# Query rows in an order in which each transpose reads 128 neighbouring floats

**Trace summary.** How to read it: one execution, slowest core, us unless ns; L and a number is a source line. 1 busy time by engine, 2 the same in 40 slices (tenths; PEclk the granted TensorE clock), 3 DMA queues, 4 the chain that set the end, 5 groups by cost and what they waited for, 6 DMA issues and landing times.

```text
span 390.5 us, 10659 instructions
## 1 busy us (share of the span) xinstructions
PE 323.6 (83%) x2058; PEld 253.8 (65%) x2059; DVE 282.6 (72%) x1232; ACT 265.4 (68%) x721; POOL 234.8 (60%) x327
## 2 busy tenths in 40 slices
PE   1999999999959999999823649988889998899960
PEld 0676666666636666766312438988889888898860
DVE  6588999889948989998488614544444676877775
ACT  1468888888847989888656116766667776776750
POOL 2523334777763777766677964666676656666671
PEclk9989999999988999999965858999999999999995
DMA  8579941387771877721112154665666869777544
GB/s 242 156 221 341 339 135 46 111 242 240 238 215 54 245 243 244 226 74 56 54 45 99 48 159 127 172 179 160 185 178 206 278 215 290 250 223 226 162 123 163
DMA packets 52356, 70.42 MB, mean 180 GB/s; under 512 B 9683, under 2 KB 42846, under 8 KB 52320
## 3 DMA queue, kind: packets, MB, share of 16 engines
q1 hardware_dynamic: 44688, 52.99, 46.8%
q0 software_dynamic: 7632, 17.07, 12.1%
HBM read 35.80 MB, written 36.18 MB: 184 GB/s over the span
## 4 chain that ended last, share of the span: by engine, by line
PE 53%; issue 16%; DVE 12%; POOL 12%; DMA 4%; ACT 2%; POOLq 1%; DVEq 1%; SPq 0%; ACTq 0%
PE ps L647 16%; PE ps L640 7%; POOL slots L1211 7%; PE ps L527 5%; PE ps L502 3%; PE ps L550 3%; PE ps L537 3%; PE ps L662 3%; PE ps L665 3%; DVE qrow L748 3%; PE ps L663 3%; PE ps L652 3%; DMA cst<-const 2%; PE ps L559 2%; POOL x L338 1%
## 5 line engine op out<-in xcount | busy, mean ns | idle before, releaser
L1274 POOL DMA_INDIRECT results<-probs,dest x95 | 93.6, 985 | 57.1 <-DVE hit L974 31.3
L748 DVE TENSOR_REDUCE qrow<-ps 128x4 fp32r<-128x512 f32 x128 | 87.5, 685 | 11.5 <-PE ps L527 7.6
L1064 ACT ACTIVATE probs<-ps 128x512 f32<-128x512 f32 x128 | 75.9, 608 | 17.7 <-PE ps L537 16.9
L1211 POOL DMA_INDIRECT slots<-slotrow,pos x64 | 69.2, 1082 | 27.2 <-issue 15.1
L647 PE MATMUL ps<-guw,probs 128*128 x380 | 79.6, 333 | 0.1
L985 DVE TENSOR_TENSOR probs<-probs,ps 128x96 f32<-128x96 f32 x95 | 24.1, 254 | 53.9 <-ACT probs L1139 52.5
L527 PE MATMUL ps<-scoring 128*128 128x512 f32 x128 | 60.1, 470 | 3.4 <-DVE qrow L748 2.8
L647 PEld LDWEIGHTS ps<-guw,probs 128*128 128x128 f32 x380 | 61.1, 195 | 0.5 <-issue 0.5
L640 PE MATMUL ps<-cst,krows 128*128 128x128 f32 x190 | 38.3, 285 | 21.0 <-issue 11.8
L1155 ACT COPY probs<-ps 128x256 f32<-128x256 f32 x95 | 35.9, 377 | 27.3 <-PE ps L640 27.1
L537 PE MATMUL ps<-scoring 128*128 128x512 f32 x128 | 52.0, 408 | 0.2
(11 more groups left out here) (123 smaller groups left out, 662.7 us busy)
## 6 DMA issues: line engine op xcount, KB each, us to landing
krows<-slots SPq DMA_DIRECT2D x95, 132.0 KB
slots<-cst SPq DMA_DIRECT2D x16, 528.0 KB, 3.4
qrow<-results SPq DMA_DIRECT2D x15, 512.0 KB, 3.9
guw<-gate_up SPq DMA_DIRECT2D x16, 384.0 KB, 5.0
slots<-cst SPq DMA_DIRECT2D x4, 1056.0 KB, 11.5
dw<-down SPq DMA_DIRECT2D x8, 384.0 KB, 6.6
krows<-ctx_k SPq DMA_DIRECT2D x4, 512.0 KB, 4.4
x<-x_in_dram SPq DMA_DIRECT2D x4, 512.0 KB, 4.9
```

The source lines that it names most:

```text
L748: nc.vector.reduce_max(qrow[:, b.slot, q * QUAD:(q + 1) * QUAD, 3, 0, g], max_ps[u % 2].rearrange("p (j t) -> p j t", t=S), AX).then_inc(m ...
L1064: nc.scalar.activation(probs[:, h, :], exp_ps[h % 2], ACT.Exp, scale=SCALE).then_inc(exp_taken, 1)
L1211: nc.gpsimd.indirect_dma_start(slots, bass.IndirectOffsetOnAxis(pos[:, b.slot, k:k + 1], 0), slotrow[:, b.slot, :], None).then_inc(scatter ...
L1274: nc.gpsimd.indirect_dma_start(results, bass.IndirectOffsetOnAxis(dest[:, t.slot:t.slot + 1], 0), yout[:, t.slot, :], None, bounds_check=N ...
```

**Starting point.**

| What | Value |
|---|---|
| Time, median of 3 runs | 392.27 us (391.44 to 394.67) |
| Span of the profiled execution | 390.5 us |
| PE busy | 323.6 us (83%) |
| PEld busy | 253.8 us (65%) |
| DVE busy | 282.6 us (72%) |
| ACT busy | 265.4 us (68%) |
| POOL busy | 234.8 us (60%) |
| Chain that ended last | PE 53%, issue 16%, DVE 12%, POOL 12%, DMA 4%, ACT 2% |
| DMA, mean over the span | 180 GB/s |

**Task.**

```python
# x: (16, 128, 256), ctx: (16, 128, 64); 32 query heads of 8 features, 8 key heads, groups of G=4
def xattn(q, k, v):                       # k = v = ctx
    qh = q.reshape(b, s, KVH, G, D).transpose(0, 2, 3, 1, 4)
    kh = k.reshape(b, s, KVH, D).transpose(0, 2, 1, 3)
    vh = v.reshape(b, s, KVH, D).transpose(0, 2, 1, 3)
    attn = softmax(einsum('bkgsd,bktd->bkgst', qh, kh) / sqrt(D))
    out = einsum('bkgst,bktd->bkgsd', attn, vh)
    return out.transpose(0, 3, 1, 2, 4).reshape(b, s, E)

x = x + xattn(layernorm(x), ctx, ctx)
h = layernorm(x)                          # 2048 rows of 256
rw, sel = top_k(softmax(h @ router_w.T), 4);  rw = rw / sum(rw)
out = x + sum over the 4 chosen of 32 experts of
          rw * ((silu(h @ gate_w.T) * (h @ up_w.T)) @ down_w.T)
```

**Modification.**

`qrow` had the order (key head, part, feature, group), so that the 128 floats that one transpose reads of a row lay 4 floats apart. They now lie in the order (half, group, key head of the half, part, feature), and each transpose reads 128 neighbours. The features of `x` are needed in the matching order: the host hands over a second copy of `x`, `x_by_group`, and SyncE loads 128 KB of it for each batch into `xn`. ScalarE normalises `xn` in place, where it used to read `x2` and write `xn` in a permuted order.

```diff
-        qrow = sb("qrow", [P, UNROLL, KVH, 4, D, G], F32R)
+        qrow = sb("qrow", [P, UNROLL, NQ, G, QUAD, 4, D], F32R)
...
+            def load_query_rows(b):
+
+                if not b.first:
+                    sp.wait_ge(query_p.sem, query_p.at("low", b.plus(-UNROLL)))
+                alone(sp)
+                sp.dma_start(xn[:, b.slot, :], x_by_group[b.one(), :, :].rearrange("o s h -> (o s) h")).then_inc(xq_in[b.slot], 16)
...
             load_keys(0)
             load_x(0)
+            load_query_rows(Idx(0, 0))
             sp.dma_start(cst[:, :], const).then_inc(const_in, 16)
             sp.dma_start(rt[:, :, :], router_t).then_inc(router_in, 16)
+            for k in range(1, UNROLL):
+                load_query_rows(Idx(0, k))
             load_x(1)
...
             def prepare(b):
+                load_query_rows(b)
                 diagonal(b)
                 blank_more(b)
...
             def transpose_q(b, q, done):
 
                 for g in range(G):
-                    src = qrow[:, b.slot, q * QUAD:(q + 1) * QUAD, :, :, g].rearrange("p j n d -> p (j n d)")
+                    src = qrow[:, b.slot, q, g, :, :, :].rearrange("p j n d -> p (j n d)")
                     last = nc.tensor.transpose(qt_ps[q][:, g * S:(g + 1) * S].bitcast(F32R), src, identr[:, :])
...
-                nc.vector.reduce_max(qrow[:, b.slot, q * QUAD:(q + 1) * QUAD, 3, 0, g], max_ps[u % 2].rearrange("p (j t) -> p j t", t=S),
+                nc.vector.reduce_max(qrow[:, b.slot, q, g, :, 3, 0], max_ps[u % 2].rearrange("p (j t) -> p j t", t=S),
...
-                if live(b.plus(-UNROLL)):
-                    alone(act)
-                    act.wait_ge(query_p.sem, query_p.at("low", b.plus(-UNROLL)))
                 alone(act)
-                to = xn[:, b.slot, :].rearrange("p (h d g) -> p h g d", h=KVH, d=D)
-                nc.scalar.activation(to, row_of(x2, b).rearrange("p (h g d) -> p h g d", h=KVH, d=D), ACT.Identity, bias=shift1[:, b.one()],
+                act.wait_ge(xq_in[b.slot], b.turns(16, 16))
+                alone(act)
+                nc.scalar.activation(xn[:, b.slot, :], xn[:, b.slot, :], ACT.Identity, bias=shift1[:, b.one()],
                                      scale=rstd1[:, b.one()]).then_inc(query_a.sem, 1)
...
-                src = xn[:, b.slot, :].rearrange("p (h n) -> p h n", h=KVH).unsqueeze(2).broadcast_to([P, KVH, 2, G * D])
-                nc.scalar.copy(qrow[:, b.slot, :, 0:2, :, :].rearrange("p h n d g -> p h n (d g)"), src).then_inc(query_a.sem, 1)
+                src = xn[:, b.slot, :].rearrange("p (r d) -> p r d", d=D).unsqueeze(2).broadcast_to([P, QH, 2, D])
+                nc.scalar.copy(qrow[:, b.slot, :, :, :, 0:2, :].rearrange("p q g j n d -> p (q g j) n d"), src).then_inc(query_a.sem, 1)
...
-                heads = xn[:, b.slot, :].rearrange("p (h n) -> p h n", h=KVH)
-                part = [qrow[:, b.slot, :, n, :, :].rearrange("p h d g -> p h (d g)") for n in range(3)]
+                heads = xn[:, b.slot, :].rearrange("p (r d) -> p r d", d=D)
+                part = [qrow[:, b.slot, :, :, :, n, :].rearrange("p q g j d -> p (q g j) d") for n in range(3)]
                 nc.gpsimd.tensor_tensor(part[2], heads, part[0].bitcast(F32), ALU.subtract).then_inc(query_p.sem, 1)
-                nc.gpsimd.memset(qrow[:, b.slot, :, 3, 0, :].bitcast(F32), 0.0).then_inc(query_p.sem, 1)
+                nc.gpsimd.memset(qrow[:, b.slot, :, :, :, 3, 0].rearrange("p q g j -> p (q g j)").bitcast(F32), 0.0).then_inc(query_p.sem, 1)
...
+        "x_by_group": np.ascontiguousarray(x.reshape(B, S, NQ, QUAD, G, D).transpose(0, 1, 2, 4, 3, 5)).reshape(B, S, H),
```

More of the change, by code:

```diff
@@ L149, in pipeline, with xattn_moe @@
         body(Idx(0, k, n))
-def xattn_moe(nc, x, ctx_rows, ctx_k, const, router_t, gate_up, down, out):
+def xattn_moe(nc, x, x_by_group, ctx_rows, ctx_k, const, router_t, gate_up, down, out):
     with ExitStack() as stack:
@@ L231, in xattn_moe @@
         hidt = sb("hidt", [I, 2, 2, P], F32R)
-        res = qrow[:, :, :, :, :, :].rearrange("p u h n d g -> p (u h n d g)").bitcast(F32).rearrange(
+        res = qrow[:, :, :, :, :, :, :].rearrange("p u q g j n d -> p (u q g j n d)").bitcast(F32).rearrange(
             "p (u k h) -> p u k h", u=UNROLL, k=TOP_K)
@@ L256, in xattn_moe @@
         k_in = [sem(f"k_in{c}") for c in chunks]
+        xq_in = [sem(f"xq_in{r}") for r in range(UNROLL)]
         router_in, weights_in = sem("router_in"), sem("weights_in")
@@ L1165, in _ @@
             nc.gpsimd.memset(neghalf[:, :], -0.5).then_inc(zeroed_p, 1)
-            nc.gpsimd.memset(qrow[:, :, :, 3, :, :].rearrange("p u h d g -> p (u h) (d g)").bitcast(F32), 0.0).then_inc(zeroed_p, 1)
+            nc.gpsimd.memset(qrow[:, :, :, :, :, 3, :].rearrange("p u q g j d -> p (u q g j) d").bitcast(F32), 0.0).then_inc(zeroed_p, 1)
             nc.gpsimd.memset(vals[:, :, :, D].rearrange("p u h -> p (u h)"), 1.0).then_inc(zeroed_p, 1)
```

**Predicted.** The attention stage was taken as bound by a chain of waits mostly over TensorE, with the query transposes on it. Terms -3.5 - 0.3 + 0.7 gave about -3 us: 389.2 us, between 385 and 394.5.

**Outcome.** New time over old: 1.0456, so slower.

| What | Before | Changed |
|---|---|---|
| Time, median | 392.15 us | 408.94 us |
| Ratio | | 1.0456, 95% interval 1.0413 to 1.0498 |
| Span of the profiled execution | 390.5 us | 406.8 us |

A forecast was written before the change was run, and what follows sets the result against it.

The forecast's parts named there:

- What the change speeds up: Attention stage: query transposes' weight load falls from 202 ns towards 144 ns, ScalarE's normalising from 844 to about 595 ns.
- What that is worth: Attention stage: about 3.5 us gained from the query transposes on the chain and 0.3 us from ScalarE's normalising.
- the 0.3 us: ScalarE's normalising: 4 us saved in all, but counted as 0.3 us because ScalarE has only 2% of the chain.
- the reading of the chain: Query transposes on TensorE: 0.03 to 0.12 us for each of 64 groups on the chain, counted as about 3.5 us.
- What the change adds at the start: Kernel start: 128 KB and one issue ahead of the constants cost 0.7 us at 180 GB/s, paid once.
- The other loads should come ahead of need: SyncE's loads of query rows after the first: they arrive before ScalarE wants them, so no cost was counted.
- The rival: Last 8 batches: rows land late behind 1.7 MB, 1.5 us lost per turn, some 401 us; slower by over 1%: 0.17.

**Why the prediction was wrong.**

The main cause: the added loads of the rows of batches 4 and 5 are issued behind 6.2 MB of blank pages in SyncE's list, and ScalarE, whose list is in order too, stands still for them. In the changed kernel it waited 15.96 us for the rows of batch 4, and the time rose by 16.8 us. With the same loads added to the old layout the kernel took 408.6 us; with the rows of batches 4 and 5 moved ahead of the blank pages it took 392.64 us, and the kernel before took 391.2 us beside these. So what was forecast as a gain of about 3 us became a loss, because the other loads were taken to come ahead of need and their wait was put at nothing.

Point by point:

- **What the change speeds up: right, as far as single instructions go.** It was said that the weight load of a query transpose would fall from 202 ns towards 144 ns and the normalising from 844 to about 595 ns. They measured 146 and 602 ns. The Trainium skill (SBUF — State Buffer, section "Door 1: The DMA port swizzle (why `[64,N]` ≈ `[32,N]`)") names cachelines of 16 bytes and says that an access which crosses to a new line pays. Floats that lie 4 apart are 16 bytes apart, and this trace agrees as far as such reads took longer, 202 against 146 ns; no run here tells lines from another cause. The same passage puts the stride that is free at 4 fp32; here a stride of 4 was not free.
- **What that is worth: sized too high.** 3.5 us were counted for the transposes and 0.3 us for ScalarE. The new layout alone, without the loads, had a ratio of 0.9992 (0.9967 to 1.0016), so by its interval a gain of 1.3 us at the most. (It does not try the 0.3 us by itself, as ScalarE still wrote a permuted order there, in 0.88 us a batch.) A second step failed here, the reading of the chain: shares of TensorE on it were taken as time that would go away. With the new layout alone, TensorE's busy time in the six turns from batch 5 to batch 11 fell from 61.24 to 57.14 us, but the turns only from 63.84 to 63.35 us. VectorE was busy for 58.25 us of these turns before, and its row maxima went from 3.6% to 13.0% of the chain. That VectorE and its exchanges with TensorE now set the turn is read from the chain; no run tried it by taking work from VectorE. Of what the trace of that kernel gained up to batch 5 (2.67 us, of which a part may be the clock), 1.25 us went again in the turn after batch 11, in which VectorE stood 3.8 us for nothing that the profile shows, against 2.1 us before. Why is open.
- **What the change adds at the start: right in size, by luck in its cause.** 0.7 us were counted for the 128 KB ahead of the constants, as bytes at the mean rate; the first normalising came at 14.09 us against 13.47 us, 0.6 us later. But the transfer of the constants took as long as before (6.46 us against 6.47 us); it was only issued 0.54 us later (at 2.20 us against 1.66 us), behind the one added issue.
- **"The other loads should come ahead of need": the step that failed, and it decided the outcome.** The order of SyncE's list was looked at for the later batches only. The rows of batch 4 are the first in the repeated part of that list, and what stands just ahead of it, in the code above it, are the eight transfers of blank pages, 16.23 us of issuing. The rows were issued at 42.18 us and landed 8.00 us later; ScalarE wanted them at 34.3 us. The trace of the kernel before shows the same stretch, 16.34 us from 25.23 us on, with batch 4 normalised at 35.89 us in the midst of it, so the wait could have been read ahead.
- **The rival: the right mechanism, at the wrong place.** It was said that the rows might stand behind other transfers, with the weights of the last 8 batches as the price, 1.5 us in each of 8 turns, 401 us in all. There only two waits are seen, both small: 1.82 and 0.71 us in the changed kernel. The blank pages were named in the rival as a part of what is written per batch, not as the block of 6.2 MB ahead of batch 4 (the first 32 pages and those of four batches).
- **A transfer and its place in the queue.** The Trainium skill (DMA: Bandwidth & Descriptors, section "Queues, rings and completion order") says that each DMA engine takes the descriptors of a ring in order. The runs agree: the same 128 KB landed 8.00 us after its issue just behind the blank pages, and ScalarE waited 15.96 us for it; issued ahead of them it landed 4.4 us after its issue and was not waited for.
- **What the loads cost where they are in time.** With the rows of batches 4 and 5 moved ahead of the blank pages, the ratio was 1.0054 (1.002 to 1.0088), against 0.9992 for the layout without any loads. The waits that are left (2.81 us for batch 6, 0.90 us for a later one) and the later start (14.18 us against 13.41 us to the first normalising) are of that order; they were not taken apart further.

**What to carry to other kernels.**

Before a load is added, go through the whole list of the engine that issues it, the part ahead of the loop too, and set beside each load when it can be issued, what is in the queue ahead of it, and when its reader comes to it: here 128 KB behind 6.2 MB came 15.96 us late. Where two engines share the work of a turn, a saving on one may be worth far less than its size: with TensorE busy for 61 and VectorE for 58 us of 64, 4.1 us less of TensorE made these turns 0.5 us shorter. A change that has two parts, here a layout and a load, is best costed as two changes: the layout alone moved the time by nothing that the runs resolve, and the load alone by 4.5%.

**What the runs showed of the hardware that was not expected.**

Issuing took long where the DMA engines had much to do: the eight issues of blank pages held SyncE for 16.23 us, about 2 us each, where a single one of 528 KB took 0.59 us later on. Moving one load out of the full stretch did not free the stretch for the next one: with the rows of batch 4 in front, the rows of batch 5 were waited for until 52.57 us, later than those of batch 4 in the changed kernel (50.30 us), and landed at about the time at which they had landed there (52.5 against 52.4 us).
